# Graph layers on one core: 64 edge slots per destination, count matmuls on row halves of the array

**Profile.** One profiled execution on the slowest core, in us unless ns is written; L12 is line 12 of the kernel. 1 busy time (PEld: TensorE's weight loads), 2 busy tenths in 40 slices (PEclk: granted clock), 3 DMA queues, 4 the chain that ended last, 5 costly groups with the idle time before them and its releaser, 6 DMA issues.

```text
span 2215.1 us, 36988 instructions
## 1 busy us (share of the span) xinstructions
PE 2062.9 (93%) x14122; PEld 1739.4 (79%) x14122; DVE 1555.8 (70%) x3175; ACT 1614.6 (73%) x3879; POOL 106.2 (5%) x90
## 2 busy tenths in 40 slices
PE   5779999999999999999999999981999999999997
PEld 4668888888888888888888888850888888888886
DVE  7689999999999999999999999882222222222222
ACT  3579889889888888889889889877555555555553
POOL 5110200020000200200000000000000000000000
PEclk9879999999999999999999999995999999999998
DMA  6022112112112112112112112105244333444431
GB/s 180 12 101 88 57 70 89 62 65 88 59 59 88 65 63 88 72 56 88 72 48 89 73 44 88 44 27 203 102 148 146 136 136 136 138 145 149 145 136 47
DMA packets 64514, 204.96 MB, mean 93 GB/s; under 512 B 11341, under 2 KB 50587, under 8 KB 51787
## 3 DMA queue, kind: packets, MB, share of 16 engines
q1 hardware_dynamic: 59851, 195.88, 24.0%
q0 software_dynamic: 2800, 5.33, 0.9%
q10 hardware_dynamic: 1680, 1.31, 0.3%
HBM read 110.99 MB, written 91.51 MB: 91 GB/s over the span
## 4 chain that ended last, share of the span: by engine, by line
PE 78%; DVE 16%; DMA 2%; ACT 2%; issue 1%; DVEq 0%; SPq 0%; ACTq 0%
PE ps_a L1825 25%; PE ps_q L1753 10%; PE ps_k L1753 9%; PE ps_m L1753 9%; PE ps_a L1753 9%; PE ps_o L1789 4%; DVE tl L1378 4%; DVE tl L1372 4%; PE ps_t L1743 3%; PE ps_h L1762 3%; DVE ohl L1357 3%; PE ps_o L1743 3%; DVE ohk L1360 2%; DMA f_in<-x1d 1%; PE ps_t L1781 1%
## 5 line engine op out<-in xcount | busy, mean ns | idle before, releaser
L1825 PE MATMUL ps_a<-halves,tur 128*128 128x512 f32 x2401 | 580.2, 397 | 56.2 <-ACT tur L1634 56.2
L1825 PEld LDWEIGHTS ps_a<-halves,tur 128*128 128x128 f32 x2401 | 449.3, 189 | 149.9 <-issue 56.6
L1571 ACT ACTIVATE tl<-tl,q 128x384 f32<-128x384 f32 (+1 forms) x833 | 502.2, 603 | 34.6 <-DVE tl L1372 34.4
L1372 DVE SCALAR_TENSOR_TENSOR tl<-K,q,K 128x384 f32<-128x384 f32 (+1 forms) x833 | 494.0, 593 | 44.3 <-ACT K L1588 14.3
L1378 DVE SCALAR_TENSOR_TENSOR tl<-tl,Cr 128x384 f32<-128x384 f32 (+1 forms) x833 | 443.4, 532 | 1.8 <-ACT tl L1571 1.2
L1580 ACT ACTIVATE djunk<-Cr 128x384 bf16<-128x384 bf16 (+1 forms) x833 | 427.3, 513 | 0.1
L1753 PE MATMUL ps_q<-hv,tl 128*128 128x257 f32 x1274 | 388.1, 391 | 13.9 <-DVE dx L1406 8.0
L1753 PE MATMUL ps_m<-hv,tl 128*128 128x257 f32 x1176 | 360.9, 389 | 8.6 <-DVE dx L1406 7.4
L1753 PE MATMUL ps_a<-hv,tl 128*128 128x257 f32 x1176 | 359.8, 388 | 8.0 <-DVE dx L1406 7.2
L1753 PE MATMUL ps_k<-hv,tl 128*128 128x257 f32 x1176 | 359.9, 388 | 7.1 <-DVE dx L1406 6.2
L1416 DVE TENSOR_TENSOR usum<-ps_a,ulo 128x256 f32<-128x256 f32 x49 | 20.8, 425 | 477.5 <-ACT ulo L1645 477.5
(11 more groups left out here) (172 smaller groups left out, 1602.1 us busy)
## 6 DMA issues: line engine op xcount, KB each, us to landing
countd<-Cr SPq DMA_DIRECT2D x49, 1568.0 KB, 5.8
ctb<-countd SPq DMA_DIRECT2D x49, 1568.0 KB, 6.8
x1d<-dx SPq DMA_DIRECT2D x49, 128.0 KB, 1.8
f_in<-x1d SPq DMA_DIRECT2D x7, 896.0 KB, 5.2
ux<-x1d SPq DMA_DIRECT2D x49, 128.0 KB, 2.2
dx<-in_x SPq DMA_DIRECT2D x48, 128.0 KB, 2.0
out<-uy SPq DMA_DIRECT2D x48, 128.0 KB, 1.7
xa<-in_x SPq DMA_DIRECT2D x2, 1536.0 KB, 18.7
```

What stands on the lines that cost most here:

```text
L1372: V.scalar_tensor_tensor(out=tl[:, t % NT, 0:n * W], in0=K1[c % 2][:, 0:n * W], scalar=q8[:, u:u + 1], in1=K2[c % 2][:, 0:n * W], op0=ALU. ...
L1571: A.activation(tl[:, t % NT, 0:n], tl[:, t % NT, 0:n], ACT.Exp, bias=q2[:, u:u + 1]) \
L1825: last = TE.matmul(ps_a[b % 2][:, 0:2 * D], tur[j][:, v, :], halves[:, u, :], start=(u == 0), stop=(u == NK - 1))
```

**Starting point.**

| | before |
|---|---|
| median of the runs | 2220.85 us |
| the profiled execution's own time | 2217.0 us |
| its span | 2215.1 us |
| mean granted TensorE clock | 0.971 |
| TensorE matmul / weight load, busy | 2062.9 us (93%) / 1739.4 us (79%) |
| VectorE busy | 1555.8 us (70%) |
| ScalarE busy | 1614.6 us (73%) |
| busy from 800 to 882 us (one chunk): TensorE, VectorE, ScalarE | 79.92, 77.33, 70.13 us |
| busy from 70 to 160 us: TensorE, VectorE, ScalarE, GpSimd | 67.68, 65.79, 56.73, 13.07 us |

**Reference program.**

```python
h = relu(layernorm(x))
hv = h @ Wv + bv;  q = hv @ wq + bq;  k = hv @ wk + bk
e = q[src] + k[dst];  c = where(e > 0, e, 0.2 * e)
ex = exp(c - segment_max(c, dst)[dst])
x = x + segment_sum(hv[src] * (ex / segment_sum(ex, dst)[dst]), dst)
# second layer: out- and in-degrees, h @ W1, (h[src] * h[dst]) @ W2, norm of a row, x + ...
```

**Patch.** Each destination now has its own 64 edge slots: the even destination of a pair lies in partitions 0 to 63, the odd one in 64 to 127. The key one-hot is 49 wide instead of 98, and each destination has a matmul of its own that contracts over 64 rows of the array at row 0 or 64, even ones into one PSUM bank and odd ones into the other; both banks are filled before `cb_full` is raised, and a fill waits until both earlier reads are done. The start of an odd destination is found by a gather of its pair's window and a count (`second_starts`), and then four gathers per index replace two. The test that no destination has too many edges is made by a comparison of `dst` with itself 64 places on (`repeats`), in place of a store and load of the starts.

```diff
 NCH = -(-NK // CB)
 GD = 2
 GK = W // GD
-KW = GD * NK
 LV = 32
 NT = 8
 LA = 4
 BG = 16
 BB = GK // BG
-BANK_G = 4
-BANKS = GK // BANK_G
+BANK_G = 8
+FILLS = GK // BANK_G
+BANKS = 2 * FILLS
+HALF = W // 2
 SPL = 160
 NSP = 10
 PSP = E // SPL // NSP
...
                     .then_inc(S[f"xd_in{n}"], 16)
             sp.wait_ge(S["pad_zero"], 1)
             sp.dma_start(xa[0:N - (NK - 1) * W, NK - 1, :], x[(NK - 1) * W:N, :]).then_inc(S["xd_in3"], 16)
-            sp.wait_ge(S["idx_made"], JB)
-            with nc.allow_non_contiguous_dma(reason="group starts"):
-                sp.dma_start(startd[0:NG + W].rearrange("(j p) -> p j", p=W), gs[:, 4, 0:NJ + 1]).then_inc(S["start_out"], 16)
-            sp.wait_ge(S["start_out"], 16)
-            for n in range(2):
-                sp.dma_start(ab[:, n, :], startd[n:n + NG].rearrange("(p j) -> p j", j=NJ)).then_inc(S["ab_in"], 16)
+            sp.wait_ge(S["dd_pad"], 1)
+            sp.dma_start(dd[0:P - 1, EC:EC + HALF], dst.rearrange("(p e) -> p e", e=EC)[1:P, 0:HALF]).then_inc(S["dd_in"], 16)
+            sp.dma_start(dd[:, 0:EC], dst.rearrange("(p e) -> p e", e=EC)).then_inc(S["dd_in"], 16)
             RD, G1 = which(sp)
 
             def load_x(b):
...
                     pool.wait_ge(S["wkey_made"], k)
                 for n, j in enumerate(batch_j(k)):
                     pool.wait_ge(S["idx_made"], j // JB + 1)
-                    for w, edge_of in ((wsrc, src), (wdst, dst)):
-                        nc.gpsimd.indirect_dma_start(w[:, n, :], None, edge_of.rearrange("(a b) -> a b", b=1),
-                                                     bass.IndirectOffsetOnAxis(gs_i[:, 1, j:j + 1], 0)) \
-                            .then_inc(S["win_in"], 16)
+                    nc.gpsimd.indirect_dma_start(wdst[:, n, :], None, dst.rearrange("(a b) -> a b", b=1),
+                                                 bass.IndirectOffsetOnAxis(gs_i[:, 1, j:j + 1], 0)).then_inc(S["cnt_in"], 16)
+                pool.wait_ge(S["cnt_made"], k + 1)
+                for n, j in enumerate(batch_j(k)):
+                    for a in range(GD):
+                        for w, edge_of in ((wsrc, src), (wdst, dst)):
+                            nc.gpsimd.indirect_dma_start(w[:, n, a * HALF:(a + 1) * HALF], None,
+                                                         edge_of.rearrange("(a b) -> a b", b=1),
+                                                         bass.IndirectOffsetOnAxis(gs_i[:, 2 + a, j:j + 1], 0)) \
+                                .then_inc(S["win_in"], 16)
 
             windows(0)
             RD, G1 = which(pool)
...
                 own(V.tensor_reduce(gs[:, 2, js], found_f[:, js, :], AX.X, ALU.add))
                 own(V.tensor_tensor(gs[:, 4, js], gs[:, 2, js], gs[:, 1, js], ALU.add))
                 own(V.tensor_scalar(gs[:, 5, js], gs[:, 4, js], float(E - W), None, ALU.min))
+                own(V.tensor_scalar(gs[:, 6, js], gs[:, 4, js], float(E - HALF), None, ALU.min))
+                V.tensor_copy(gs_i[:, 2, js], gs[:, 6, js])
                 V.tensor_copy(gs_i[:, 1, js], gs[:, 5, js]).then_inc(S["idx_made"], 1)
+
+            def second_starts(k):
+                js, n = slice(KJ * k, min(KJ * k + KJ, NJ)), len(batch_j(k))
+                dve.wait_ge(S["cnt_in"], 16 * (KJ * k + n))
+                own(V.tensor_tensor(w_hi[:, 0:n, :].bitcast(f32), wdst[:, 0:n, :], over_slots(thc[:, js], n, W), ALU.is_le))
+                own(V.tensor_reduce(gs[:, 3, js], w_hi[:, 0:n, :].bitcast(f32), AX.X, ALU.add))
+                own(V.tensor_tensor(gs[:, 3, js], gs[:, 3, js], gs[:, 5, js], ALU.add))
+                own(V.tensor_scalar(gs[:, 7, js], gs[:, 3, js], float(E - HALF), None, ALU.min))
+                V.tensor_copy(gs_i[:, 3, js], gs[:, 7, js]).then_inc(S["cnt_made"], 1)
+
+            def repeats():
+                dve.wait_ge(S["dd_in"], 32)
+                own(V.tensor_tensor(below[0][:, 0:EC], dd[:, 0:EC], dd[:, HALF:HALF + EC], ALU.is_equal))
+                own(V.tensor_reduce(dd_any[0:P, :], below[0][:, 0:EC], AX.X, ALU.max))
 
             def rows_out(u0, u1):
                 for u in range(u0, u1):
...
 
             def window_keys(k):
                 js, n = batch_j(k), len(batch_j(k))
-                dve.wait_ge(S["win_in"], 16 * 2 * (KJ * k + n))
+                dve.wait_ge(S["win_in"], 16 * 4 * (KJ * k + n))
                 if k:
                     dve.wait_ge(S["wkT"], k)
                 own(V.tensor_scalar(w_hi[:, 0:n, :], wsrc[:, 0:n, :], 7, None, ALU.logical_shift_right))
                 own(V.scalar_tensor_tensor(out=w_lk[:, 0:n, 0, :], in0=w_hi[:, 0:n, :], scalar=-float(W),
                                            in1=wsrc[:, 0:n, :], op0=ALU.mult, op1=ALU.add))
                 for i, j in enumerate(js):
-                    last = V.tensor_scalar(wdst[:, i, :].bitcast(f32), wdst[:, i, :], n2g[:, j:j + 1], float(NK), ALU.add, ALU.mult)
+                    for a, less in enumerate((n2g, n2h)):
+                        at = slice(a * HALF, (a + 1) * HALF)
+                        last = V.tensor_scalar(wdst[:, i, at].bitcast(f32), wdst[:, i, at], less[:, j:j + 1], float(NK),
+                                               ALU.add, ALU.mult)
                 own(last)
                 own(V.tensor_tensor(wdst[:, 0:n, :].bitcast(f32), wdst[:, 0:n, :].bitcast(f32), w_hi[:, 0:n, :], ALU.add))
-                V.tensor_scalar(w_lk[:, 0:n, 1, :], wdst[:, 0:n, :].bitcast(f32), -1.0, float(KW), ALU.max, ALU.min) \
+                V.tensor_scalar(w_lk[:, 0:n, 1, :], wdst[:, 0:n, :].bitcast(f32), -1.0, float(NK), ALU.max, ALU.min) \
                     .then_inc(S["wkey_made"], 1)
 
             stats(0)
...
             norms(2)
             stats(3)
             starts(2)
+            repeats()
             rows_out(16, 22)
             starts(3)
             rows_out(22, 28)
             norms(3)
+            second_starts(0)
             rows_out(28, 32)
             starts(4)
             own(V.tensor_copy(io_lo[:], slot[:].unsqueeze(2).to_broadcast([W, W, 2])))
...
             own(V.tensor_reduce(st4[:, 0:1], qk[:, :, 0], AX.X, ALU.max))
             own(V.tensor_reduce(st4[:, 3:4], qk[:, :, 0], AX.X, ALU.min))
             own(V.tensor_scalar(st4[:, 1:2], st4[:, 3:4], -1.0, None, ALU.mult))
-            dve.wait_ge(S["ab_in"], 32)
-            own(V.tensor_tensor(ab[:, 2, :], ab[:, 1, :], ab[:, 0, :], ALU.subtract))
-            V.tensor_reduce(st4[:, 2:3], ab[:, 2, :], AX.X, ALU.max).then_inc(S["st_made"], 1)
+            V.tensor_copy(st4[:, 2:3], dd_any[:]).then_inc(S["st_made"], 1)
             dve.wait_ge(S["stT"], 1)
             own(V.tensor_reduce(st1[0:3, 0:1], mx[0:3, 0:W], AX.X, ALU.max))
             V.tensor_scalar(st_d[0:3, 0:3], ident[0:3, 0:3], st1[0:3, 0:1], None, ALU.mult).then_inc(S["sd_made"], 1)
...
                 g0 = b * GK + i * BG
                 dve.wait_ge(S["keys_made"], g0 // (KJ * W) + 1)
                 if n >= 2:
-                    dve.wait_ge(Z["cb_full"], BB * (n - 1))
+                    dve.wait_ge(Z["cb_full"], BG // BANK_G * (n - 1))
                 V.tensor_tensor(ohl[n % 2][:], io_lo[:].unsqueeze(1).to_broadcast([W, BG // 2, W, 2]),
                                 keyv[:, 0, g0:g0 + BG].rearrange("p (g a) -> p g a", a=2).unsqueeze(2)
                                 .to_broadcast([W, BG // 2, W, 2]), ALU.is_equal)
-                V.tensor_tensor(ohk[n % 2][:], io_key[:].unsqueeze(1).to_broadcast([W, BG // 2, KW, 2]),
+                V.tensor_tensor(ohk[n % 2][:], io_key[:].unsqueeze(1).to_broadcast([W, BG // 2, NK, 2]),
                                 keyv[:, 1, g0:g0 + BG].rearrange("p (g a) -> p g a", a=2).unsqueeze(2)
-                                .to_broadcast([W, BG // 2, KW, 2]), ALU.is_equal).then_inc(Z["oh_full"], 1)
+                                .to_broadcast([W, BG // 2, NK, 2]), ALU.is_equal).then_inc(Z["oh_full"], 1)
 
             def tile3(c, u):
                 n = len(chunk(c))
...
                                     one_hots(CB * (c + 1) + i // BB, i % BB)
                             if u == PRESENT_AT:
                                 maxima(c + 1)
+                        if u == COUNT_AT:
+                            for k in key_batches(c):
+                                second_starts(k)
                         if u == KEYS_AT:
                             for k in key_batches(c):
                                 window_keys(k)
...
             RD, G1 = which(act)
 
             def copy_bank(m):
-                b, r = m // BANKS, m % BANKS
-                act.wait_ge(Z["cb_full"], m + 1)
-                if r == 0 and b >= 2 * CB:
+                b, r, a = m // BANKS, m % BANKS // 2, m % 2
+                act.wait_ge(Z["cb_full"], m // 2 + 1)
+                if r == 0 and a == 0 and b >= 2 * CB:
                     act.wait_ge(Z["w_made"], NK * (b // CB - 1))
```

(52 more changed lines are left out.)

**Effect.** Slower: a run takes 1.9% more time than it did.

The changed kernel takes 2264.15 us (2262.72 to 2264.76, 4 runs) against 2221.16 us before, a ratio of 1.0194 (95% interval 1.0181 to 1.0207): 43 us slower, where 19 were forecast. The profiled execution's span went from 2215.1 to 2260.8 us, 45.7 us more.

What follows compares the result with a forecast made beforehand. Chunks were taken as mostly TensorE-bound, with VectorE's chain first in each. From 2221, -21 for chunks, +5 for odd-offset counts and +32 before and in the first chunk gave 2237; predicted 2240 us, range 2185 to 2320.

Steps and rivals of the forecast that it cites:

- Setup: Before the chunks: second offsets ready near 80 us, sixteen gathers end near 103, key work blocks rows: about +18 us.
- Chunk 0's counts: In the first chunk's 24 half fills, filling both banks before reading both takes 1.7 us, not 1.1: about +14 us.
- The chunk stage: Sixteen and a third chunks of 82 us: net -1.3 us each, -21, plus some +5 for odd-offset counts.
- The matmuls: In the chunks' half fills, sixteen matmuls take 0.40 us where eight took 0.37: 0.7 us more per chunk.
- VectorE's relief: In each chunk, halved key one-hots save VectorE 5 us; at most 4.5 comes back, 2 taken.
- The extra counts for odd offsets: In six chunks, counts for odd offsets add about 1.7 us of VectorE, some +5 us.
- The two rivals: Chunk stage: half fills wait at both ends, about 2340, chance 0.25; row halves work at once, 2175 us, faster overall 0.33.

**Why the direction was right and the size wrong.**

The forecast was 2240 us, 19 more than before; measured were 43 more. The time lies in three places.

**Setup, forecast +18, measured +22.** It said that the offsets of the odd destinations would be ready near 80 us, that sixteen gathers at 1.25 us each would end near 103, and that VectorE's key work on what they bring, which had begun at 84 us, would block the projected rows behind it. The trace shows the offsets at 83.5, the last gather issued at 102.6, the key work at 105.1 after 14.7 us of idle VectorE, and the last rows at 121. With the key work moved behind the rows the first one-hot of chunk 0 came 14.1 us earlier, some 2 of them variation, and the kernel took 2251.1 us, 31.7 over the kernel before on the same chip in place of 43.0. Not in the sum was the comparison of `dst` with itself, 3.6 us of VectorE ahead of the offsets and the rows; the offsets came 3.5 us later than it had them.

**Chunk 0's counts, forecast +14, measured +13.** It said that filling both banks and then reading both would make matmuls and copies take turns. The cycle went from 1.10 to 1.7 us. With each bank handed over by itself in that chunk the stage fell from 47.3 to 36.7 us and the kernel took 2254.1 us; with the copies written side by side, 0.50 us in place of 0.61, the stage fell from 47.3 to 42.9.

These two, both ahead of the chunks, are the main cause of the loss: 35.3 of the 45.7 us between the two traces. They were forecast at 32, so the miss lies elsewhere.

**The chunk stage, forecast -21 and +5 for the extra counts, measured +13.9.** This is the step that failed, by 30 us, and all three of its terms did.

- The matmuls. "Sixteen then take 0.40, or 0.7 us more per chunk" priced them in a stream and put the changes between whole array and row halves at nothing, which stood apart as a rival. From the first count matmul to the first sum matmul it is 0.32 us, less than the 0.37 before; but 0.10 is lost on the way in, where nothing was, and the first sum matmul behind the fill takes 0.10 over its own step in place of 0.07. A half fill costs 0.52 us against 0.44, 1.9 us of a chunk.
- VectorE's relief. "I take 2" was a guess between 0 and 4.5 us per chunk. With the one-hots made wide again and all else as changed, the chunks took 11.3 us more, 0.7 per chunk, though VectorE's one-hots had given back 4.9 us of its own time per chunk. TensorE had stood still for VectorE little: its wait once a chunk for the emptying of the sums' banks fell from 28.8 to 22.7 us over the whole stage.
- The extra counts for odd offsets. They cost nothing that shows. The chunk from 424.3 us on holds one (VectorE 75.5 us busy, 74.2 in the chunk before it), and both take 83.1 us.

The first term alone, 1.9 us in fifteen and a third chunks, is 29 us; less 11 it would be 18, and measured were 13.9. The traces show where the 4 us between them lie: the relief was larger than that run took back. In a middle chunk (82.2 us before, 83.1 after) the wait for the emptied bank is 0.4 us shorter and a wait of 0.45 us for a tile of weights is gone, 0.9 us, some 14 over the stage. With the wide one-hots the first of them came back and the second did not as it had been.

**The two rivals were both half right and nearly cancelled.** One said that the engine waits at both ends of a half fill, 0.42 us, and gave 2340; the wait is there, but it is about 0.2 us. The Trainium skill's TensorEngine Tiling (Array Packing), Key Properties, says that a change of tiling mode drains the engine; the gaps in this trace agree with it, and over the whole array the one on the way in was gone (a step of 0.44 in place of 0.53). The other said that the row halves would work at the same time and gave 2175. They do: sixteen matmuls start within 0.21 us, and with one half issued after the other the kernel took 2314 us. But what they save is what the way in and out costs. With the same sixteen matmuls over the whole array, without row halves, a half fill took 0.51 us and the chunks 1320.8 us against 1322.8. In the chunk stage the row halves bought nothing; they pay for the doubled number of matmuls, for which 49 columns in place of 98 do not make up: over the whole array sixteen took 0.42 us at 26 ns each, where eight of 98 columns had taken 0.37 at 46. The Trainium skill's TensorEngine Tiling (Array Packing), Instruction Overhead, puts a floor of some 60 cycles under a matmul on this chip, an estimate of 25 ns at 2.4 GHz; the trace's 26 agree. Where no sums stand between the fills, in chunk 0's counts, the row halves did pay: 47.3 us against 54.6 over the whole array, at granted clocks of 0.53 and 0.50.

That ScalarE's copies grew by 0.11 us, 5 us of each chunk, was not forecast and costs nothing there: with them at 0.50 us again the chunks took 1321.3 us.

**What to carry to other kernels.**

Splitting a matmul into two on row halves pays only when the stretch between two changes of tiling is long: here each change cost 0.1 us, and sixteen short matmuls gained just the 0.2 us of two. Count the step of the first full-array matmul behind the stretch as part of its price, and compare it with what that matmul paid before. Before adding a gather whose result a later one needs, look at what stands behind its consumer in the same engine's program; here one moved line was worth some 11 us, a quarter of the loss. Before counting on a faster engine, add up how long the limiting one stands still for it: of 4.9 us saved on VectorE per chunk 0.7 to 0.9 reached the end.

**What the runs showed of the hardware.**

- Alternating row halves start in pairs 26 ns apart at a granted clock of 1.00 (two matmuls of 49 columns each time); over the whole array the same sixteen step by 26 ns each, 0.42 us in all.
- ScalarE's copy of 392 counts from PSUM took 0.50 us when the bf16 results lay side by side and 0.61 us when they lay two places apart.
- An indirect gather of 128 windows took GpSimd 1.25 us to issue, 0.94 busy and 0.30 before the next, whether each brought 128 edges or 64; halving the window and doubling their number doubles the time.
